# The dense work on the last, mostly padded unit of nodes made one chunk wide in a graph network kernel

**Trace summary.** One profiled execution on the slowest core, in us unless ns is written; L12 is line 12 of the kernel. 1 busy time (PEld: TensorE's weight loads), 2 busy tenths in 40 slices (PEclk: granted clock), 3 DMA queues, 4 the chain that ended last, 5 costly groups with the idle time before them and its releaser, 6 DMA issues.

```text
span 5244.2 us, 74619 instructions
## 1 busy us (share of the span) xinstructions
PE 4734.3 (90%) x25659; PEld 2544.1 (49%) x25659; DVE 1572.7 (30%) x2983; ACT 1364.7 (26%) x2522; POOL 2487.6 (47%) x1708
## 2 busy tenths in 40 slices
PE   4555555999999999999999799999999999999999
PEld 3555555444444444444555345444444444444444
DVE  9999998100000001100332003113022030220742
ACT  7999999100000111111210002102021020110410
POOL 4888888888888888888888800000000000000100
PEclk7655556999999999999999899999999999999999
DMA  9999998899999999999899886785867858668477
GB/s 343 343 337 341 327 340 224 248 331 293 297 262 295 294 284 306 269 298 288 244 272 262 210 297 195 245 268 168 296 210 228 285 167 284 218 214 286 140 238 249
DMA packets 792328, 1402.59 MB, mean 267 GB/s; under 512 B 268308, under 2 KB 513000, under 8 KB 760808
## 3 DMA queue, kind: packets, MB, share of 16 engines
q1 hardware_dynamic: 552012, 1342.89, 77.3%
q0 software_dynamic: 225792, 0.70, 7.9%
q10 hardware_dynamic: 14364, 56.99, 2.9%
HBM read 1160.09 MB, written 240.26 MB: 267 GB/s over the span
## 4 chain that ended last, share of the span: by engine, by line
PE 42%; POOL 29%; issue 7%; DVE 0%; POOLq 0%; ACT 0%; DMA 0%; ACTq 0%; SPq 0%; DVEq 0%
PE psum L1046 33%; POOL C_adj L603 22%; POOL W_adj L603 7%; PE psum L994 2%; PE psum L996 2%; PE psum L1001 1%; PE psum L998 1%; PE psum L1026 0%; POOLq L597 0%; POOL arena L577 0%; PE psum L974 0%; PE psum L1141 0%; PE psum L1157 0%; PE psum L978 0%; PE psum L1137 0%
## 5 line engine op out<-in xcount | busy, mean ns | idle before, releaser
L1046 PE MATMUL psum<-arena 128*128 128x512 f16 (+3 forms) x14014 | 3668.3, 422 | 43.5 <-DMA arena<-C_adj 30.1
L1046 PEld LDWEIGHTS psum<-arena 128*128 (+2 forms) x14014 | 1669.7, 123 | 1983.4 <-issue 872.0
L603 POOL DMA_INDIRECT W_adj<-arena x784 | 1215.6, 1550 | 279.4 <-issue 241.7
L603 POOL DMA_INDIRECT C_adj<-arena x784 | 1217.5, 1553 | 240.3 <-issue 240.3
L854 POOL TENSOR_TENSOR arena<-arena 128x512 f32 (+1 forms) x13 | 21.6, 1665 | 1693.5 <-DVE arena L1639 1693.5
L477 DVE TENSOR_SCALAR_CACHE_REDUCE arena<-arena 128x2048 bf16<-128x2048 f32 (+5 forms) x294 | 571.9, 2006 | 0.0
L551 PE MATMUL psum<-arena 128*128 (+1 forms) x6664 | 211.3, 166 | 390.0 <-ACT arena L311 322.6
L303 ACT ACTIVATE arena<-arena 128x1280 bf16<-128x1280 f32 (+4 forms) x490 | 426.6, 880 | 40.9 <-ACT arena L311 28.2
L311 ACT ACTIVATE arena<-arena 128x1280 bf16<-128x1280 bf16 (+4 forms) x490 | 424.2, 866 | 0.0
L551 PEld LDWEIGHTS psum<-arena 128*128 128x128 bf16 x6664 | 207.1, 104 | 396.1 <-issue 356.3
L1908 DVE COPY arena<-psum 128x512 f32<-128x512 f32 (+1 forms) x39 | 23.2, 653 | 1002.7 <-PE psum L1103 1002.7
(11 more groups left out here) (278 smaller groups left out, 2476.8 us busy)
## 6 DMA issues: line engine op xcount, KB each, us to landing
arena<-C_adj SPq DMA_DIRECT2D x653, 384.0 KB, 3.8
arena<-C_adj SPq DMA_DIRECT2D x441, 512.0 KB, 4.6
arena<-W_adj SPq DMA_DIRECT2D x196, 1024.0 KB, 5.2
arena<-W_adj SPq DMA_DIRECT2D x163, 768.0 KB, 4.5
arena<-C_adj SPq DMA_DIRECT2D x294, 288.0 KB, 3.7
arena<-W_adj SPq DMA_DIRECT2D x98, 832.0 KB, 5.3
W_adj<-arena SPq DMA_DIRECT2D x24, 3200.0 KB
W_adj<-arena SPq DMA_DIRECT2D x24, 3072.0 KB
```

The costliest lines, as they stand in the source:

```text
L603: return pool.indirect_dma_start(table, bass.IndirectOffsetOnAxis(idx[:, t:t + 1], 0), values[:, of:of + 1], None, compute_op=ALU.add)
L1046: ins = pe.matmul(psum[:, bank + b, 0:width], lhs, ring[:, slot, offset + b * BANK:offset + b * BANK + width], start=begin and part == 0, ...
```

**Old kernel.**

| | before |
|---|---|
| median of 3 runs | 5249.51 us (5244.81 to 5253.94) |
| span of the profiled execution | 5244.2 us |
| TensorE (PE) busy | 4734.3 us, 90% |
| VectorE (DVE) / ScalarE (ACT) busy | 30% / 26% |
| GpSimd (POOL) busy | 47%, from the start to about 3015 us |
| chain that ended last | PE 42%, POOL 29%, issue 7% |
| L1046, products with the table | 3668.3 us busy |
| L994 to L1001, gate products | 404.7 us busy |
| DMA | 267 GB/s over the span |

**Task.**

```python
def _L2_gnn_ref(x, edge_index, enc_w1, enc_b1, enc_w2, enc_b2, conv_w, gru_wih, gru_whh, ...):
    h = jnp.maximum(x @ enc_w1.T + enc_b1, 0.0) @ enc_w2.T + enc_b2
    def step(h, w):
        m = h @ w
        agg = jax.ops.segment_sum(m[src], dst, num_segments=n_nodes)
        gi = agg @ gru_wih.T + gru_bih
        gh = h @ gru_whh.T + gru_bhh
        ir, iz, i_n = jnp.split(gi, 3, axis=1)
        hr, hz, h_n = jnp.split(gh, 3, axis=1)
        r = jax.nn.sigmoid(ir + hr)
        z = jax.nn.sigmoid(iz + hz)
        n = jnp.tanh(i_n + r * h_n)
        return ((1.0 - z) * n + z * h, None)
    h, _ = jax.lax.scan(step, h, conv_w)              # 5 steps
    h = jnp.maximum(h, 0.0)
    out = jnp.maximum(h @ dec_w1.T + dec_b1, 0.0) @ dec_w2.T + dec_b2
    return jax.nn.sigmoid(out)

x = _layernorm(x + _L0_gnn_ref(...))    # 3 GCN convolutions, edge weights; h @ Wl + bl
x = _layernorm(x + _L1_gnn_ref(...))    # 2 SAGE layers: x @ W_self + mean of neighbours @ W_neigh
x = _layernorm(x + _L2_gnn_ref(...))    # the one above
x = _layernorm(x + _L3_gnn_ref(...))    # 1 GCN convolution, no edge weights
```

**Change tried.** The dense products and transposes of unit 12 are made 128 columns wide, or run over one chunk, where they were 512 columns or four chunks. The products with the adjacency table, VectorE, ScalarE, GpSimd and the transfers are as before. `block_width(12)` is 128 and that of every other unit 512; inside a hardware loop the unit's number is a register, and the width is 512.

```diff
 def block_width(b):
-    return min(BANK, NP - b * BANK)
+    return min(BANK, NP - b * BANK) if isinstance(b, int) else BANK
+
+
+def real_chunks(j):
+    return block_width(j) // P
...
             def products(j, q):
...
-                    for c in range(UC):
+                    for c in range(real_chunks(j)):
...
             def gate_products(j, banks):
+                n = block_width(j)
                 for gate in range(2):
-                    pe.matmul(psum[:, banks[gate], :], gates[:, gate * D:(gate + 1) * D], unit(fm, j),
+                    pe.matmul(psum[:, banks[gate], 0:n], gates[:, gate * D:(gate + 1) * D], unit(fm, j)[:, 0:n],
                               start=True, stop=False)
-                    pe.matmul(psum[:, banks[gate], :], wt[f"whhT{gate}"], unit(h_fm, j), start=False,
+                    pe.matmul(psum[:, banks[gate], 0:n], wt[f"whhT{gate}"], unit(h_fm, j)[:, 0:n], start=False,
                               stop=True).then_inc(s["probs_in"], 1)
-                pe.matmul(psum[:, banks[2], :], wt["whhT2"], unit(h_fm, j), start=True, stop=True)
+                pe.matmul(psum[:, banks[2], 0:n], wt["whhT2"], unit(h_fm, j)[:, 0:n], start=True, stop=True)
 
             def last_gate(j, bank):
-                pe.matmul(psum[:, bank, :], gates[:, 2 * D:], unit(fm, j), start=True, stop=True) \
+                n = block_width(j)
+                pe.matmul(psum[:, bank, 0:n], gates[:, 2 * D:], unit(fm, j)[:, 0:n], start=True, stop=True) \
                     .then_inc(s["products"], 1)
...
             def seconds(j, q):
...
-                    for c in range(UC):
+                    for c in range(real_chunks(j)):
                         ins = pe.transpose(psum[:, bank, c * P:(c + 1) * P], unit_out[:, q, c, :], ident)
...
-                    for c in range(UC):
+                    for c in range(real_chunks(j)):
                         ins = pe.transpose(psum[:, 4, c * P:(c + 1) * P],
...
             def encoded(j, q):
...
-                pe.matmul(psum[:, 4 + q, :], wt["E1T"], unit(h_fm, j), start=True, stop=True) \
+                n = block_width(j)
+                pe.matmul(psum[:, 4 + q, 0:n], wt["E1T"], unit(h_fm, j)[:, 0:n], start=True, stop=True) \
...
-                pe.matmul(psum[:, 6 + q, :], wt["E2T"], unit(fm, j), start=True, stop=True) \
+                pe.matmul(psum[:, 6 + q, 0:n], wt["E2T"], unit(fm, j)[:, 0:n], start=True, stop=True) \
...
-                for c in range(UC):
+                for c in range(real_chunks(j)):
                     ins = pe.transpose(psum[:, 4 + q, c * P:(c + 1) * P], unit(h_fm, j)[:, c * P:(c + 1) * P], ident)
...
             def decoded(j):
...
-                pe.matmul(psum[:, 5, :], wt["D1T"], unit(h_fm, j), start=True, stop=True).then_inc(s["dec_in"], 1)
+                n = block_width(j)
+                pe.matmul(psum[:, 5, 0:n], wt["D1T"], unit(h_fm, j)[:, 0:n], start=True, stop=True) \
+                    .then_inc(s["dec_in"], 1)
...
-                for c in range(UC):
+                for c in range(real_chunks(j)):
                     ins = pe.matmul(psum[:, 4, c * D:(c + 1) * D], own_in[:, j % 2, c * P:(c + 1) * P],
```

**After the run.** Run time stayed within half a per cent, down by 0.44%.

| | before | after |
|---|---|---|
| median | 5250.8 us (5244.8 to 5253.9, 4 runs) | 5226.7 us (5223.6 to 5229.9, 4 runs) |
| ratio | | 0.9956, 95% interval 0.9942 to 0.9970 |
| span of the profiled execution | 5244.2 us | 5227.3 us |

The kernel became 0.44% faster: by the interval 16 to 30 us, where 21.8 were forecast. First the page of the kernel after: the busy time of each engine, the chain that ended last, and the groups of the products with the table (line L1052 now) and of two gate products (L999, L1001).

A forecast was written before the change was run, and what follows sets the result against it. TensorE was taken to bound the part behind the C_adj wait, GpSimd's fill the part before; GRU steps 15.1, output stage 3.5 and encoder 3.2 sum to 21.8 us saved, giving 5228 us, between 5219 and 5237.

The forecast's parts named there:

- Work ahead of the wait: First convolutions and early SAGE units: about 4 us less TensorE work only lengthens the wait for GpSimd's C_adj fill.
- What a narrowed product gives: TensorE's dense products: 512 wide 0.86 us, 128 wide 0.22, so each narrowed product gives 0.64 us.
- The GRU step: Four GRU steps: each gains 3.44 + 0.33 us after a stall of about 0.4; 15.1 us in all.
- The output stage: Output stage: 5.2 us saved, about 3.5 remain because the last chunk needs unit 12's features from VectorE.
- The encoder: Encoder: six products dropped (1.3), two narrowed (1.3), six transposes dropped (0.65): 3.2 us, chunks covering its waits.
- The other side: C_adj sweeps behind each step, paced by transfers, give back all gains: 5249 us; chance 0.08 for within 0.2%.

**Why the prediction was right, and where a step missed.**

The main cause: behind TensorE's long wait for C_adj (29.95 us, until 3014.9) it hardly idles, busy for 1476.6 of the 1483 us from 3337 to 4820, and in each of the four GRU steps the last, mostly padded unit costs it 3.76 us less. One step fell from 334.69 to 330.93 us, 15.05 us for four; with the GRU stages alone narrowed a step took 330.85 us and the kernel 5230.7 instead of 5250.7. The encoder's last unit gave 3.3 us and the output stage 3.0; no run narrowed one of these two alone. That is 21.3 us by the trace; the medians give 24.1, with an interval of 16 to 30.

- **Work ahead of the wait counts for nothing.** The forecast gave the narrowed first convolutions and early SAGE units no gain, since GpSimd's fill of C_adj sets the end of the wait. With only those narrowed the kernel took 5250.1 us against 5250.7, and the wait ended at 3015.1 instead of 3013.7. In all five kernels it ended 4.98 to 5.18 us behind the start of GpSimd's last fill, with TensorE waiting for 29 to 39 us. Right; that the narrowing lengthens the wait shows in that one run (39.15 us) and not in the full change (29.95 us, 29.24 before).
- **What a narrowed product gives.** The forecast took 0.86 us for a 512-wide float32 product and 0.22 for a 128-wide one. After the change the six gate products start 0.22 us apart: 4313.79 to 4314.91 is five of them. Right. The Trainium skill, page "TensorE: Matmul & The Clock Gate", section "Wait — 56ns, not 53.3ns?", gives the start-to-start of matmuls at 2.4 GHz as N / 2.4 ns + 2.5 ns, and 215.7 ns as measured for 512 columns; the trace agrees (56 float16 products with the table from 5010.49 to 5022.57 us, 215.7 ns each, at a granted clock of 1.00).
- **The GRU step.** Six narrow gate products and three dropped transposes spare 3.86 + 0.33 = 4.2 us of issue time. The forecast took off 0.4 for TensorE's wait for the first sigmoid, and said that VectorE's 512-wide chain fixes the time from the transposes of unit 11 to those of unit 12: 3.77 a step. Measured: 3.76 on average and 3.67 to 3.87 in the single steps, with a wait of 0.27 and a distance of 7.46 us that had been 7.44. That these losses come from the full-width ScalarE and VectorE work is shown: with both 128 wide on unit 12 as well, the wait is gone, the distance is 7.34 and a step takes 330.44 us. The mechanism is right and the wait a little too large; that the sum agrees to 0.01 is partly luck. The wait's working does not come out of its rows either: it moved the sigmoid up by 0.64 us, yet put its end near 4321.7, 1.0 ahead of the 4322.70 of the trace before. The sigmoid did end 1.14 us earlier, counted from the first gate product: the first product gave 0.64, and the sigmoid started only 0.58 us behind the start of the second, now narrow too, where it had been 1.06.
- **The output stage.** The forecast was a gain of 3.5 of the 5.2 us saved, the rest lost in front of the last chunk of sweep 0, which would wait for VectorE's features of unit 12. This step failed in its place. From start to start TensorE was spared 5.1 us and lost 2.1 of them earlier: 0.3 in front of the decoder's first product of unit 11, waiting 0.17 us for the gate of unit 12, and 1.6 in front of its second, waiting 1.45 us for the decoder's ScalarE pass of unit 11. (The other 0.2 went right behind these two waits.) That pass stands behind unit 12's tanh, and the tanh waits for VectorE, which is still busy with unit 10 until 4999.25. Held up there, TensorE came to the last chunk at 5010.49 + 6 x 1.73 = 5020.9, behind the features (5020.18), and did not wait for them. With ScalarE and VectorE narrow on unit 12 too, the 1.45 fell to 0.73 and the stretch from unit 12's gate products to the end of sweep 0 from 28.10 to 26.98 us. That VectorE can move up by only some 1.5 us was right, it moved up by 1.6, counted from unit 12's first gate product; the wait that follows from it was another. The gain was 3.0.
- **The encoder.** Forecast 3.2, measured 3.27 in its last unit. Over the whole stretch from the wait to the first GRU step the saving does not show: 322.3 us before, 322.2 after, and 322.8 and 323.9 in the two runs that left the encoder wide. After the change 3.15 us more went by ahead of that unit: about 1.0 up to the end of the first 96 products behind the wait (23.81 us for them and 22.86 before, at granted clocks of 0.82 and 0.88 from 3013 to 3040), and about 2.2 in the encoder's units, where the granted clock was lower for longer.
- **The other side.** Transfers that pace the sweeps would have kept a GRU step at 334.7 us. They did not: it fell to 330.93 us, with as many bytes moved.

The stretches below show the clock. Each row of this view has the busy time of five engines, the granted clock of TensorE, the DMA share and GB/s; the first is the kernel before, the second the one after, both in the encoder's second unit.

```profile
3200.00:3220.00 20.00, 19.22 (x93) 10.11 (x94) 9.59 (x38) 7.95 (x16) 1.23 (x2) 0.99 0.50 141
```

```profile
3200.00:3220.00 20.00, 19.22 (x85) 10.91 (x85) 9.59 (x39) 6.68 (x14) 0.62 (x1) 0.82 0.35 103
```

The encoder's first units leave TensorE idle (busy for 4.35 of the 8 us from 3178 to 3186 before the change, at a granted clock of 1.00), and then the clock falls: 0.53 was granted from 3186 to 3200 us, close to the lower of its two levels, 1.2 of 2.4 GHz. When it comes back differs by some us: between 3200 and 3220 us it was at 0.99 in the one run and at 0.82 in the other. The two profiled runs with narrow early stages besides this one had 0.86 and 0.76 there, the one with wide early stages besides the kernel before had 1.00. Whether the narrowing ahead of the wait brings this about is not shown, with one profiled execution each. What is left of the difference between the trace's 21.3 us and the medians' 24.1 was not looked into further; it is within the interval.

**What to carry to other kernels.**

Trimming padded work pays by where it stands: here it was worth nothing ahead of a wait that another engine ends, and behind that wait 3.76 of the 4.2 us that the bottleneck engine is spared in a GRU step. When work is cut on one engine only, look for the engines that stay full width: the first operation they must finish for the bottleneck's next instruction, and every pass that stands behind one of them in an engine's fixed order, become the new waits, as in the output stage here. Where one gain is below the run-to-run spread, the distance between two marks of the timeline can still show it: the four GRU steps took 1338.8 us in both kernels that left them wide, and 1323.7 and 1323.4 in the two that narrowed their products alone. Not every stretch repeats so well; the output stage, untouched, took 364.7 us in one run and 363.8 in another.

**What the runs showed of the hardware.**

- In the output stage ScalarE loads a function table before the first sigmoid of a unit: 1.28 us at 4995.16, and the sigmoid began only at 4996.46, 1.8 us behind the start of the product it reads (4994.69). That made the gates late there and not in the GRU steps, where the sigmoid follows without a load. The Trainium skill, page "ScalarE: Activation LUTs", section "What ACT_TABLE_LOAD costs", gives about 1283 ns for such a load; the trace agrees with 1.28 us. The further 1380 ns of drain that it counts to a switch do not show here: the load began 0.15 us behind the pass before it, and the sigmoid 0.02 us behind the load.
- The end of the wait for C_adj moved between 3013.7 and 3017.4 us in five profiled runs, and the start of GpSimd's last fill with it, between 3008.7 and 3012.2, with the same work on GpSimd in all (784 fills of 1.55 us each). The three runs with narrow early stages are the latest; the cause stays open.
- Of a sigmoid on 512 columns, 0.69 us, 0.37 are left on 128 columns; of a VectorE pass of 0.69 us, 0.29. A float32 product falls from 0.86 to 0.22 us, so here TensorE gains more from narrow work than the two engines that have to keep up with it.
